# Attention with relative positions between two FFN passes: third layer norm moved one slot, and FFN units moved from TensorE to VectorE

## The edit

- The third layer norm moves from the end of slot 116 to the end of slot 117 on VectorE, behind the copy of the last maxima. The transposes that follow it move from slot 119 to 120, and the bottleneck from 120 to 121.
- In the third pass TensorE sums 3 units and no longer 6; ScalarE rectifies 7 and no longer 10; VectorE makes 9 units of its own and no longer 6, and sums 13 in all.
- ScalarE's units lie in slots 122 to 127, one each and two in slot 124 (before: two each in 122 to 126). VectorE's sum begins in the code of slot 122 (before: 123), and its total stands in slot 128 (before: 127).
- The widening of the third pass leaves slot 128 on TensorE and stands behind batch 1's attention projection.
- The ring of PSUM banks for exponents keeps four banks (0, 2, 3, 4) to the end, and the late outputs use bank 7, not 4; the third pass takes other banks for its bottleneck and its output.
- GpSimd's second biased copy (batch 1's input plus the output bias) waits for the last layer norm's tiles (`xn_ready`, 48) and no longer for the exponents of unit 14.

```diff
--- before.py
+++ after.py
@@ -40,16 +40,16 @@
 KS = HD * len(Q_PART)
 KM = KS + 3
 
-PE_UNITS = (9, 10, 6, 9)
+PE_UNITS = (9, 10, 3, 9)
 ACT_UNITS = 4
 OWN_UNITS = tuple(INNER - n - ACT_UNITS for n in PE_UNITS)
 ACT_ORDER = ((0, 9, 1, 2, 10, 3, 4, 11, 5, 6, 12, 7, 8),
              (0, 10, 1, 2, 11, 3, 4, 12, 5, 6, 13, 7, 8, 9),
-             (0, 6, 1, 7, 2, 3, 8, 4, 9, 5),
+             (3, 4, 0, 5, 1, 6, 2),
              (0, 9, 1, 2, 10, 3, 4, 11, 5, 6, 12, 7, 8))
 DVE_ORDER = ((13, 9, 14, 10, 11, 15, 12),
              (14, 10, 11, 15, 12, 13),
-             (10, 6, 11, 7, 12, 13, 8, 14, 9, 15),
+             (7, 3, 8, 4, 9, 5, 10, 6, 11, 12, 13, 14, 15),
              (13, 9, 14, 10, 11, 15, 12))
 for made, summed, shared in zip(ACT_ORDER, DVE_ORDER, PE_UNITS):
     assert sorted(made) == list(range(shared + ACT_UNITS)) and sorted(summed) == list(range(shared, INNER))
@@ -65,19 +65,20 @@
 SLOTS = UNITS * QT
 
 AT_SLOT = SLOTS - Q_LEAD
-NORM_SLOT = SLOTS - S_LEAD - 1
+
+NORM_SLOT = SLOTS - S_LEAD
 XNT_SLOT = NORM_SLOT + 3
 S_SLOT = XNT_SLOT + 1
-RELU_SLOT = S_SLOT + 2
-RELUS = (2, 2, 2, 2, 2)
+RELU_SLOT = S_SLOT + 1
+RELUS = (1, 1, 2, 1, 1, 1)
 SUM_SLOT = RELU_SLOT + len(RELUS)
-assert sum(RELUS) == len(ACT_ORDER[2]) and SUM_SLOT < SLOTS
+assert sum(RELUS) == len(ACT_ORDER[2]) and SUM_SLOT <= SLOTS
 
 
 OUT_BANK = 1
-T_EARLY, T_BANKS, T_LATE = (0, 3), (0, 2, 3, 4), (0, 2, 3)
+T_EARLY, T_BANKS = (0, 3), (0, 2, 3, 4)
 S_BANKS = (5, 6, 7)
-LATE_BANK = 4
+LATE_BANK = 7
 
 
 def rings():
@@ -104,7 +105,7 @@
     for j in range(Q_FIRST):
         t_entry(("qe", j), T_EARLY)
     for n in range(-S_LEAD, SLOTS + 2):
-        banks = T_EARLY if n < 0 else T_BANKS if n < XNT_SLOT else T_LATE
+        banks = T_EARLY if n < 0 else T_BANKS
         if Q_FIRST <= n + Q_LEAD < SLOTS:
             t_entry(("qe", n + Q_LEAD), banks)
         if n in (AT_SLOT, AT_SLOT + 1):
@@ -393,8 +394,8 @@
 
         NORM_BANKS = ((0, 1), (4, 5), (0, 1), (1, 2), (5, 6), (0, 1))
         Q_BANKS, K_BANKS, V_BANK = ((2, 3), (4, 1)), ((0, 1), (2, 4)), (2, 1)
-        FFN_S, FFN_HIDDEN = (2, 6, 7, 2), (3, 7, 5, 3)
-        FFN_OUT = ((0, 1), (4, 1), (6, 7), (0, 1))
+        FFN_S, FFN_HIDDEN = (2, 6, 6, 2), (3, 7, 5, 3)
+        FFN_OUT = ((0, 1), (4, 1), (4, 6), (0, 1))
 
         def dve_units_before(r):
             return sum(len(order) for order in DVE_ORDER[:r])
@@ -708,7 +709,8 @@
             rstd_of(4)
             x_biased_of(0, x1[:, 0:QT, :])
             rstd_of(5)
-            pool.wait_ge(t_filled, T_DONE[UNITS - 2])
+
+            pool.wait_ge(xn_ready, 6 * QT)
             x_biased_of(1, x1[:, QT:2 * QT, :])
 
         @block.scalar
@@ -1094,9 +1096,9 @@
                     layer_norm(4, x1_of[0])
                 if n == XNT_SLOT:
                     xn_t_copy(4)
-                if n == RELU_SLOT + 1:
+                if n == RELU_SLOT:
                     hidden_sum(2)
-                if n == SUM_SLOT:
+                if n == SLOTS:
                     g_total(2)
 
             for n in range(-S_LEAD, SLOTS + 2):
@@ -1361,8 +1363,6 @@
                 if n == S_SLOT:
                     bottleneck(2)
                 hidden_sum(2, [j for j in relus_of(n - 1) if j < PE_UNITS[2]])
-                if n == SUM_SLOT + 1:
-                    widen(2)
 
             pe.wait_ge(q_scaled, 2)
             pe.wait_ge(k_shifted, 2)
@@ -1384,6 +1384,7 @@
             pe.wait_ge(at_by_dve, 1)
             for c in range(2):
                 project_out(c, 2 + c, proj_in_psum)
+            widen(2)
             transposes(5)
             bottleneck(3)
             hidden_sum(3, range(PE_UNITS[3]))
```

## The program it belongs to

```python
def ffn(x):                                   # M = 64 channels, 16 inner units each
    s = einsum('btd,dm->btm', x, Win) + bin_
    h = relu(s[..., None] * W1 + b1)
    g = einsum('btmh,mh->btm', h, W2) + b2
    return einsum('btm,md->btd', g, Wout) + bout

def attn(x):
    q, k, v = ...                             # k and v repeated 4 times over the heads
    q = q * (1.0 / hd) ** 0.5
    scores = einsum('bhqd,bhkd->bhqk', q, k)
    dist = clip(pos[None, :] - pos[:, None], -127, 127) + 127
    scores = scores + einsum('bhqd,kqd->bhqk', q, E[dist])
    return (softmax(scores) @ v) @ Wo.T

x = x + 0.5 * ffn(layernorm(x))
x = x + attn(layernorm(x))
x = x + 0.5 * ffn(layernorm(x))
```

## The kernel as it stood

| | |
|---|---|
| time, median of 3 runs | 547.4 us (542.85 to 550.59) |
| profiled execution, its own time | 541.8 us |
| profiled execution, its span | 539.8 us |
| mean granted TensorE clock | 0.918 |
| busy: TensorE / VectorE / ScalarE / GpSimd | 87% / 80% / 73% / 39% |
| chain that ended last | PE 55%, DMA 19%, DVE 19%, issue 4% |

### One profiled run, no edit

How to read it: one execution, slowest core, us unless ns; L and a number is a source line. 1 busy time by engine, 2 the same in 40 slices (tenths; PEclk the granted TensorE clock), 3 DMA queues, 4 the chain that set the end, 5 groups by cost and what they waited for, 6 DMA issues and landing times.

```text
span 539.8 us, 13251 instructions
## 1 busy us (share of the span) xinstructions
PE 469.2 (87%) x4884; PEld 244.2 (45%) x4884; DVE 433.7 (80%) x1117; ACT 391.6 (73%) x733; POOL 209.5 (39%) x435
## 2 busy tenths in 40 slices
PE   0787538899999999999899999999989999799756
PEld 0333213345454554645555554555546555334423
DVE  5776636898898898989799899989988899717474
ACT  0584332467898998989799899989988677669234
POOL 6810066775534534354253435344433510300030
PEclk9999555759999999999899999999999999979958
DMA  4004899799968868896867889788696600000011
GB/s 123 1 0 145 244 310 356 251 298 279 329 205 273 242 226 255 252 317 207 263 216 239 238 258 318 220 270 248 217 265 220 197 4 1 4 2 1 0 39 39
DMA packets 82282, 102.19 MB, mean 189 GB/s; under 512 B 4891, under 2 KB 78331, under 8 KB 82219
## 3 DMA queue, kind: packets, MB, share of 16 engines
q1 hardware_dynamic: 81426, 100.86, 59.9%
q10 hardware_dynamic: 792, 0.50, 0.4%
HBM read 61.52 MB, written 39.44 MB: 187 GB/s over the span
## 4 chain that ended last, share of the span: by engine, by line
PE 55%; DMA 19%; DVE 19%; issue 4%; ACT 1%; SPq 1%; POOL 1%; DVEq 0%; ACTq 0%
PE ps L1266 16%; DMA q<-max_row 13%; PE ps L1243 10%; PE ps L1252 9%; DVE far_max L1031 6%; PE ps L1225 6%; PE ps L1149 4%; DMA qe_dram<-qe_stage 4%; DVE score_copy L1028 3%; PE ps L1209 2%; PE ps L1283 2%; DVE bias L898 1%; PE ps L1125 1%; PE ps L1139 1%; PE ps L1167 1%
## 5 line engine op out<-in xcount | busy, mean ns | idle before, releaser
L810 ACT ACTIVATE probs<-ps 128x512 f32<-128x512 f32 x512 | 278.9, 613 | 53.1 <-PE ps L1252 52.7
L1225 PE MATMUL ps<-k,q 48*128 48x256 bf16 (+3 forms) x928 | 190.9, 298 | 8.9 <-DVE near_max L1028 8.1
L1031 DVE TENSOR_REDUCE far_max<-ps 128x1 f32<-128x512 f32 x256 | 174.6, 687 | 16.2 <-PE ps L1225 13.5
L1028 DVE CUSTOM_DVE_ANT_0 score_copy<-ps,bias 128x512 bf16<-128x512 f32 x256 | 166.0, 685 | 26.1 <-PE ps L1225 17.0
L1243 PEld LDWEIGHTS ps<-ident,bias 64*128 64x128 f32 x1408 | 126.3, 141 | 121.5 <-ACT probs L810 94.8
L1252 PE MATMUL ps<-q,k 51*128 51x384 bf16 (+3 forms) x896 | 175.8, 290 | 0.0
L1243 PE MATMUL ps<-ident,bias 64*128 64x64 f32 x1408 | 163.6, 234 | 12.4 <-DMA q<-max_row 11.1
L1266 PE MATMUL ps<-probs,v_all 128*32 128x512 f32 x1024 | 138.5, 613 | 0.2 <-ACT probs L810 0.2
L803 ACT COPY qe_stage<-ps 128x512 f32<-128x512 f32 x128 | 73.9, 584 | 43.9 <-PE ps L1209 28.2
L621 POOL TENSOR_SCALAR_AFFINE_SELECT bias<-bias 128x384 f32<-128x384 f32 (+1 forms) x64 | 37.0, 578 | 133.0 <-DMA bias<-qe_dram 132.9
L1225 PEld LDWEIGHTS ps<-k,q 48*128 48x128 bf16 x928 | 73.9, 96 | 23.2 <-DVE near_max L1028 13.2
(11 more groups left out here) (102 smaller groups left out, 359.9 us busy)
## 6 DMA issues: line engine op xcount, KB each, us to landing
bias<-qe_dram SPq DMA_DIRECT2D x64, 768.0 KB, 6.8
qe_dram<-qe_stage SPq DMA_DIRECT2D x64, 512.0 KB, 7.8
q<-q_rows SPq DMA_DIRECT2D x32, 192.0 KB, 7.3
k<-k_rows SPq DMA_DIRECT2D x32, 102.0 KB
bias<-in_x SPq DMA_DIRECT2D x2, 512.0 KB, 6.0
out<-bias SPq DMA_DIRECT2D x4, 256.0 KB, 2.5
q_rows<-bias SPq DMA_DIRECT2D x1, 768.0 KB, 3.6
q_rows<-late_rows SPq DMA_DIRECT2D x1, 768.0 KB, 4.9
```

What stands on the lines that cost most here:

```text
L810: act.activation(probs[:, 4 * (n % 2) + t, :], ps[:, from_bank, :], ACT.Exp).then_inc(t_freed, 1)
L1028: dve.tensor_tensor_reduce(score_copy[:, t, :], ps[:, from_bank, :], bias[:, s, h, qt, :], 1.0, -3.0e38, ALU.add, ALU.max, near_max[:, par ...
L1031: dve.tensor_reduce(far_max[:, par, tile:tile + 1], ps[:, from_bank, :], AX_X, ALU.max).then_inc(s_freed, 1)
L1225: yield pe.matmul(ps[:, entry[1], P * place:P * (place + count)], q_set[rows, s, h, P * qt:P * qt + P], k_set[rows, ks, variant, P * kt:P ...
```

## Measured

Run time went down by 1.1%.

| | before | after |
|---|---|---|
| time, median of 20 runs each | 545.83 us (541.89 to 550.59) | 541.08 us (534.57 to 546.64) |
| ratio | | 0.9886, 95% interval 0.9856 to 0.9915 |
| profiled execution, own time / span | 541.8 / 539.8 us | 537.84 / 535.7 us |
| mean granted clock | 0.918 | 0.921 |
| busy TensorE / VectorE | 87% / 80% | 87% / 82% |

The kernel became 1.1% faster (0.85% to 1.44% by the interval, about 6.2 us). The forecast was 543.8 us, 3.6 less than the 547.4 known then.

What follows compares the result with a forecast made beforehand. VectorE was taken to bound the stretch's end, keeping only 4.6 of some 8.5 us gained, with 1.0 lost to TensorE's clock: 547.4 - 4.6 + 1.0 = 543.8 us, range 539 to 548.5.

Steps and rivals of the forecast that it cites:

- begin the last unit 3.7 us earlier: Last sixteen slots: with the norm behind the maxima's copy, TensorE goes on near 468.1 us, 3.7 us earlier.
- VectorE became the bound: End of the third pass: VectorE's own units and total put the last output's division near 501.1 us, before 505.7.
- a fourth bank for the exponents could not help: Third pass's slots: four banks letting TensorE run ahead can't help where ScalarE paces; no gain counted.
- The clock behind TensorE's idle time: Attention transposes and projection: after about 5 us idle TensorE's clock may fall early, costing 1 us.
- The tail behind: Work after the attention transposes and projection: unchanged, so no time gained or lost there.
- Three units fewer on TensorE and ScalarE: Slots that ScalarE paces in the third pass: fewer units take out about 1.6 us.
- TensorE's own path up to there: For TensorE alone, the last output would come near 497 us, not 505.1.
- the late widening: Behind the last weighing: the widening (1.64 us) leaves the path, worth 1.0 us.

## Review

### Why the prediction was right, and where it was mis-sized

The forecast was 543.8 us, 3.6 less than the 547.4 then known, with 539 to 548.5 as its range. The measured median is 541.08 us, inside the range, against 545.83 before: 4.75 less by the medians, about 6.2 by the ratio 0.9886 (0.9856 to 0.9915), and 5.63 by the traces, counted from the last row maximum. The main steps held. That the sum came so near is in part luck: against the forecast, the stretch up to the last output's division gained 1.4 us more and the last norm 2.0 more, while the slow clock between them cost 1.4 more.

**The main cause is the order of two things on VectorE.** Before, the last maxima were in PSUM at 462.62 us, but VectorE copied them out only at 468.47, behind the whole layer norm (7.5 us). The exponents of the last unit need these maxima by way of a DMA. TensorE waited 1.88 us for it and then worked from 472 to about 479 us at a granted clock of 0.50, the lower of its two levels (1.2 GHz of 2.4). With the norm alone moved one slot later in the kernel before, and its transposes and bottleneck with it, the kernel took 0.991 of the time before (0.9855 to 0.9965), 4.97 us less by the trace. With the norm alone put back in the changed kernel, TensorE waited 4.20 us for the maxima and the kernel was as slow as before the change (1.0014; 0.9968 to 1.0059). The forecast let TensorE begin the last unit 3.7 us earlier. With the norm alone moved, the first exponent of that unit started 3.7 us earlier (7.95 us behind the last row maximum, not 11.61), and with the whole change 4.4 (7.17).

**VectorE became the bound, as forecast.** It was to reach the last output's division near 501.1 us, 40.1 behind the last row maximum, because it has nine units of its own at 1.90 us, and five of them, with the total, stand behind the last unit that ScalarE makes for it. It did so 38.8 us behind that maximum, with TensorE's last output ready 4 us sooner and TensorE idle for 4.90 us (forecast: about 5). With three of these own units left out of the changed kernel's sum, 5.7 us of VectorE's work, the division came 3.83 us earlier. So the move of units to VectorE is not where the gain comes from: with six units on TensorE again the trace of the changed kernel is 2.3 us shorter (ratio to before 0.9843, 0.9773 to 0.9913; from four runs; the interval does not part it from the changed kernel's 0.9886).

**Four terms were mis-sized or missing.**

1. The step by which a fourth bank for the exponents could not help, since ScalarE paces, was wrong. In the changed kernel with three banks again from slot 119 on, the last of ScalarE's units for VectorE started 28.50 us behind the last row maximum, not 26.89, and the division came 40.38 us behind it, not 38.77. These 1.61 us are about the gap of 1.4 between the forecast 40.1 and the measured 38.8. ScalarE was taken as never waiting in those slots; with three banks its rows show waits for TensorE's scores, one of 0.45 us right ahead of that unit.
2. The clock behind TensorE's idle time was priced at 1.0 us. It cost 2.4: from the division to the last norm 7.84 us, not 5.41, with the transposes at 1.78 (1.06) and the projection at 3.75 (2.02). With VectorE's work cut, TensorE idled 1.05 us there and both ran at granted clock 1.00, in 1.06 and 2.02 us. The Trainium skill, "TensorE: Matmul & The Clock Gate", section "What's actually happening", says that the throttled state is the default and activity releases the throttle; the trace agrees, with 0.56 granted from 502 to 504 us, right behind the 4.90 us idle, 0.50 from 504 to 508.5, and 0.92 from 508.5 to 512, behind the transposes and the projection.
3. The tail behind was called unchanged in work. TensorE's widening was laid into it, beside VectorE's norm, and the time changed too. Before, GpSimd's biased copy of the residual (2.40 us) started while VectorE scaled the last norm's tiles, and those eight tiles took 4.17 us; now it waits for them, and they take 2.14. The stage with the norm fell from 8.59 to 6.57 us, and with GpSimd's old wait put back alone it was 8.59 again. The forecast had no term for the diff's one line on GpSimd.
4. Three units fewer on TensorE and ScalarE were priced at 1.6 us. With six units back in the changed kernel, TensorE's transposes of the last output started 36.59 us behind the last row maximum, not 34.05, so the units cost 2.5. TensorE's own path up to there was forecast 8.1 us shorter and came out 10.0 shorter (44.07 to 34.05). This gain stayed hidden behind VectorE.

How VectorE was held is visible in its busy time on the norm's line, in windows before, while and after GpSimd's copy runs (the kernel before), and in the changed kernel:

```profile
514.30:515.30 1.00, 0.92 (x4) 0.50 0.00 0
515.30:517.70 2.40, 2.40 (x3) 0.50 0.00 0
517.70:518.80 1.10, 0.84 (x4) 0.50 0.00 0
```

```profile
512.30:514.60 2.30, 2.14 (x8) 0.54 0.00 0
```

Three tiles touch the 2.40 us in which GpSimd's copy runs, and VectorE is busy for all of it. A tile takes 0.34 us at the median, and with the copy out of the way eight of them take 2.14 us. Of the eight tiles before, the longest took 2.37 us: one instruction was stretched over nearly the whole of GpSimd's. The Trainium skill, "SBUF — State Buffer", section "Who interferes with whom", gives the rule: VectorE and GpSimd share a pair of ports as an exclusive lock, `tensor_scalar` can use a mode that needs it, and whoever comes second is blocked for the whole of the other's instruction. The trace agrees: the longest tile's 2.37 us is nearly GpSimd's 2.40.

By the traces, then: 5.99 us less up to the division, 2.43 more for the slow transposes and projection, 2.02 less in the norm, 0.05 less behind: 5.63. The sum of the parts undone one by one (norm 6.42, GpSimd's wait 2.95, banks 1.96, units -2.33) is 9.0 and not 5.63; they are not independent. In each kernel TensorE idles and its clock changes in other places, which may be why; no run parts this. Nor was the late widening tried alone, so no run shows the 1.0 us that the forecast gave it. The two kernels with six units on TensorE, one with the norm alone moved and one with all the rest of the change, differ by 1.83 us up to the division (39.29 and 37.46), and the fourth bank, the units' slots and the late widening share that.

What stays open: why TensorE's clock fell in the projection when six units were back (3.39 us behind 1.05 and 0.88 us idle) and stayed full behind the same pauses with three units left out (2.02 us). No run was made to tell this.

### What to carry to other kernels

On an engine that works in order, put the short step that a transfer and another engine hang on (here a 0.27 us copy) in front of long work that nobody waits for yet (7.5 us of layer norm); the slot boundary on paper may hide that they are neighbours. Before moving work to an engine that looks idle, find the last input it gets and add up what it still has to do behind that; here some 10 us stood behind the last unit of ScalarE's, and TensorE idled and lost its clock. Treat a changed wait on GpSimd as a change to VectorE, when both work on SBUF at that time: here the wait decided whether eight tiles took 4.17 us or 2.14.

### What the runs showed of the hardware that was not expected

- One VectorE `tensor_scalar` of 128x128 f32 (0.34 us at the median) took 2.39 us while a GpSimd addition of 128x1024 f32 (2.42 us) ran, in the third layer norm before, and 2.37 us beside one of 2.40 in the last norm. The third layer norm still has this collision, in every kernel here: its eight tiles take 4.2 us.
- The fourth FFN pass, the same instructions in all eight kernels, took 13.67 to 14.77 us from the residual to its total. The spread lies in TensorE's eighteen matmuls on the units: the chain gives them 10.83 us with three units left out and 9.72 in the changed kernel. It goes with the moment at which the granted clock rose from 0.50 to 1.00: 6.9 to 7.4 us behind the residual in the four kernels with 13.67 or 13.68 us, 7.6, 8.5 and 8.9 in those with 13.77, 14.18 and 14.41, and 9.7 in the one with 14.77. What sets that moment is not shown.
- The same program up to the last scores reached the last row maximum between 460.96 and 469.94 us in eight profiled executions. Spans of single executions can't be compared for a change of 5 us in the tail; counted from a common mark, the stage with the last norm agrees within 0.02 us where nothing in it changed (8.59 three times, 6.56 or 6.57 five times). Not every stage does: from the division to the norm it was 7.68 to 8.00 us in four kernels with the same idle time of 4.9 us, which differ in how long the transposes ran at the lower clock (1.63 to 1.94 us).
